# The row of maxima one step later in each turn of attention, and the later blocks of C in the fifth step

**Trace summary.** How to read it: one execution, slowest core, us unless ns; L and a number is a source line. 1 busy time by engine, 2 the same in 40 slices (tenths; PEclk the granted TensorE clock), 3 DMA queues, 4 the chain that set the end, 5 groups by cost and what they waited for, 6 DMA issues and landing times. The chain is left out here.

```text
span 3033.7 us, 49937 instructions
## 1 busy us (share of the span) xinstructions
PE 2770.1 (91%) x16000; PEld 1523.7 (50%) x16000; DVE 2326.8 (77%) x4431; ACT 2398.5 (79%) x4985; POOL 2266.0 (75%) x1681
## 2 busy tenths in 40 slices
PE   4478777789999999999999988999999999999988
PEld 2122222345555555555555545666666666666553
DVE  6599999979989999999998976555555555555549
ACT  4455454469999999999999986999999999999940
POOL 1399999959999999899999984666666666666630
PEclk7799999989999999999999998999999999999989
DMA  2466666345555555555555530000000000000000
GB/s 80 127 170 161 160 160 166 120 106 130 136 128 134 130 132 132 130 131 131 134 130 132 129 84 1 1 1 1 1 1 1 1 1 1 1 1 1 1 1 32
DMA packets 67256, 244.06 MB, mean 80 GB/s; under 512 B 12337, under 2 KB 23601, under 8 KB 66482
## 3 DMA queue, kind: packets, MB, share of 16 engines
q1 hardware_dynamic: 66994, 240.87, 31.8%
HBM read 234.93 MB, written 5.90 MB: 79 GB/s over the span
## 5 line engine op out<-in xcount | busy, mean ns | idle before, releaser
L1227 POOL TENSOR_TENSOR p_lo<-p,p_hi 128x768 f16<-128x768 f32 x864 | 1420.6, 1644 | 452.2 <-ACT p L1044 451.1
L1115 DVE TENSOR_REDUCE max_parts<-max_ps 128x1 f32<-128x384 f32 x1728 | 943.2, 551 | 551.3 <-PE max_ps L834 523.3
L1043 ACT ACTIVATE p_hi<-s_ps,escale 128x384 f16<-128x384 f32 x1728 | 1014.7, 587 | 154.6 <-PE s_ps L820 87.9
L1044 ACT ACTIVATE p<-s_ps,escale 128x384 f32<-128x384 f32 x1728 | 1009.7, 584 | 0.0
L834 PE MATMUL max_ps<-xT_hi,q_hi 128*128 128x384 f16 x1728 | 568.7, 330 | 13.4 <-DVE max_parts L1115 10.9
L818 PE MATMUL s_ps<-q_hi,xT_hi 128*128 128x384 f16 x1728 | 565.9, 327 | 1.2 <-ACT p L1044 1.1
L853 PE MATMUL pv_ps<-p_hi,tok_hi 128*128 128x384 f16 x1728 | 563.8, 326 | 3.0 <-POOL p_lo L1227 0.7
L819 PE MATMUL s_ps<-q_lo,xT_hi 128*128 128x384 f16 x1728 | 564.3, 327 | 0.0
L820 PE MATMUL s_ps<-q_hi,xT_lo 128*128 128x384 f16 x1728 | 564.2, 327 | 0.0
L855 PE MATMUL pv_ps<-p_hi,tok_lo 128*128 128x384 f16 x1728 | 563.3, 326 | 0.0
L854 PE MATMUL pv_ps<-p_lo,tok_hi 128*128 128x384 f16 x1728 | 563.3, 326 | 0.0
(11 more groups left out here) (218 smaller groups left out, 3046.5 us busy)
## 6 DMA issues: line engine op xcount, KB each, us to landing
rows<-rows_dram SPq DMA_DIRECT2D x384, 384.0 KB, 5.1
dx_rows<-rows_dram SPq DMA_DIRECT2D x256, 256.0 KB, 4.2
dx_rows<-rows_dram SPq DMA_DIRECT2D x64, 128.0 KB, 3.0
xin<-in_xin SPq DMA_DIRECT2D x1, 2304.0 KB
xres<-in_xin SPq DMA_DIRECT2D x2, 1152.0 KB, 7.1
out<-out_sb SPq DMA_DIRECT2D x8, 256.0 KB, 2.0
wqkvT<-in_wqkvT SPq DMA_DIRECT2D x1, 1536.0 KB, 6.5
rows_dram<-delta SPq DMA_DIRECT2D x2, 576.0 KB, 5.6
```

Source lines behind the costliest of these rows:

```text
L1043: nc.scalar.activation(p_hi[:, n % PR, j, :], src, ACT.Exp, scale=sc).then_inc(exp_hi, 1)
L1044: nc.scalar.activation(p32[:, n % PR, j, :], src, ACT.Exp, scale=sc).then_inc(exp_in, 1)
L1115: nc.vector.tensor_reduce(mxp[:, M % 2, i, c:c + 1], mps[:, n % 2, 0:W], AX.X, ALU.max).then_inc(mx_part, 1)
L1227: nc.gpsimd.tensor_tensor(p_lo[:, n % PR], p32[:, n % PR], p_hi[:, n % PR], ALU.subtract).then_inc(lo_in, 1)
```

**Starting point.**

| | us |
|---|---|
| median of 3 runs | 3042.75 |
| lowest, highest | 3040.26, 3045.19 |
| the profiled execution's own time | 3035.5 |
| span of the profile | 3033.7 |
| busy: PE, DVE, ACT, POOL | 2770.1, 2326.8, 2398.5, 2266.0 |
| 870 to 1750 us (attention with the scan), busy PE, DVE, ACT, POOL | 868.47, 804.93, 832.14, 806.50 |
| 1850 to 2820 us (attention alone), busy PE, DVE, ACT, POOL | 964.14, 544.35, 874.06, 646.56 |

**Reference program.**

```python
# layer 0, per direction
delta = jax.nn.softplus(xt @ Wd + bd); Bm = xt @ WB; Cm = xt @ WC
dA = jnp.exp(delta[..., None] * A)
dBx = (delta * xt)[..., None] * Bm[:, :, None, :]
_, h = jax.lax.associative_scan(combine, (dA, dBx), axis=1)
y = jnp.einsum('bldn,bln->bld', h, Cm) + Dp * xt
...
# layer 1, attention: 2 batches, 2304 tokens of 128, 8 heads of 128
scores = jnp.einsum('bhid,bhjd->bhij', q, k) * d ** (-0.5)
A = jax.nn.softmax(scores, axis=-1)
z = jnp.einsum('bhij,bhjd->bhid', A, v)
return z.transpose(0, 2, 1, 3).reshape(B, N, h * d) @ w_out + b_out
```

**Change tried.** The row of maxima is written by TensorE, and taken by ScalarE, in the step kp 8 of a turn and not in kp 7. The blocks of C after the first are made and copied in kp 4 of each eighth turn, not in kp 8: their wait is now for the sum of y (`y_in`) and not for the row of maxima, and the wait for their copy (`c_in`) stands before the output of kp 5 and not before the projection of the next turn.

```diff
-ROW_AT = 7
+ROW_AT = 8
+C_AT = 4
@@ project
-                if scan and T > 0 and T % TU == 0:
-                    pe.wait_ge(c_in, T // TU + 1)
@@ output
                 if scan:
                     pe.wait_ge(y_in, T)
+                    if T % TU == TU - 1:
+                        pe.wait_ge(c_in, T // TU + 2 if T + 1 < NF else NC)
@@ TensorE, in each step
                     if scan and kp == 2 and is_turn(T - 1):
                         sum_y(T - 1)
+                    if scan and kp == C_AT and T % TU == TU - 1 and T + 1 < NF:
+                        pe.wait_ge(y_in, T)
+                        rows_c(T // TU + 1, misc)
                     if kp == OUT_AT and is_turn(T - 1):
                         output(T)
                     if kp == ROW_AT and is_turn(T + 1):
                         max_row(T)
-                    if scan and kp == KP - 1 and T % TU == TU - 1 and T + 1 < NF:
-                        pe.wait_ge(row_in, T + 2)
-                        rows_c(T // TU + 1, misc)
```

**After the run.**

| | before | after |
|---|---|---|
| median, us | 3042.11 | 3031.95 |
| lowest, highest | 3039.33, 3045.19 | 3028.94, 3040.11 |
| runs | 14 | 14 |
| span of the profile | 3033.7 | 3028.5 |

The account below looks back on a forecast made before the run. The prediction took TensorE to set the pace in both attention stages; 3042.75 us less about 8 us, all from 48 turns with the scan (7 to 10.5 us) and nothing from the second stage, gave 3034.5 us, range 3029 to 3041.

Parts of the forecast that it names:

- TensorE paces the stages, and a wait taken from it reaches the end: Both attention stages: TensorE's matmuls follow at 0.16 us while ScalarE and VectorE wait for it; time taken there shortens the whole.
- With the scan, 0.15 to 0.22 us a turn, 7 to 10.5 us: First attention stage, row of maxima: moving it one step later removes TensorE's wait for max_neg in 48 turns.
- The lower bound: Stage with the scan: 0.15 us a turn, the row's cost there 0.54 us against 0.39 us in the stage without scan.
- The upper bound: Stage with the scan: 0.22 us a turn, from TensorE's listed wait for max_neg, 7.3 us in 33 turns.
- a wait at the maxima of the eighth step: TensorE reaches them 0.5 us sooner and waits for VectorE's reduction; gain shrinks to 0 to 3 us; within 0.2% had 0.32.
- Nothing in attention alone: Second attention stage, without the scan: the row costs 0.39 us, VectorE isn't late, so the change removes nothing.
- The blocks of C only move, at no cost or gain: C blocks, a few matmuls and copies made five times: they only move; the new wait should find their copy done.
- ScalarE could take the row too late for the projection: TensorE waits 0.1 us or more in each of 96 turns, some 10 us, giving 3045 us; slower had chance 0.06.

**Why the prediction was right in its time and wrong in two of its steps.**

The prediction was 3034.5 us, in a range of 3029 to 3041 us; measured were 3031.95 us. A turn below is the work on one block of 384 queries, 48 of them in each of the two attention stages, in nine steps; max_neg is the negated maximum of a block, three numbers a partition, from which TensorE writes the row.

**The main cause.** In every turn TensorE, which paces both attention stages, waited at the row of maxima for VectorE's max_neg: 0.38 us with the scan and 0.22 us in attention alone. One step later max_neg has long been there, and the row costs only its own 0.17 us. But VectorE is still busy with max_neg and what stood ahead of it, and its next reduction comes late too: the maxima of the eighth step now wait 0.26 and 0.10 us for it. So the waits fell by 0.12 us a turn and the turns by 0.10 us (23.95 to 23.85 and 22.03 to 21.93 us), 9.6 us in 96 turns; measured were 3042.11 to 3031.95 us. The wait wasn't removed; about a third with the scan and half alone was. Moving only the row gave the same turns (but for the five that make C), moving only C gave nothing (3041.13 us, ratio 1.0000).

**TensorE paces the stages, and a wait taken from it reaches the end.** Right. Each shortening of its waits showed in the turn within 0.02 us, down to 23.68 and 21.82 us in the kernel with another negation and another order of the reductions (3015.01 us).

**With the scan, 0.15 to 0.22 us a turn, 7 to 10.5 us.** Wrong in size: 0.10 us a turn, near 5 us. Two things were off. First, the wait itself was larger than either bound, 0.38 us. The lower bound subtracted, as the row's own cost, 0.39 us taken from the other stage, where the row costs 0.17 us and 0.22 us are waiting. The upper bound came from the list of waits. It counts idle time from the modelled end of the matmul ahead, 0.33 us after its start, while the next matmul can start 0.16 us after it. So the list has 0.22 us where 0.38 us were lost (PE, before):

```profile
1200.21 0.33 PE L855 MATMUL pv_ps<-p_hi,tok_lo 128*128 128x384 f16 x1
1200.76 0.33 PE L786 MATMUL misc_ps<-ident,max_neg 128*128 128x128 f16 x3 [0.22 <-DVE max_neg L1123]
```

Second, and this is the step that failed: the part given back was named in the prediction, as a wait at the maxima of the eighth step, but as a risk and not as a term. It was worked out for the second pair of matmuls and reduction in that step (maxima near 1202.0 us, a reduction from 1201.45 us). The first pair is the one that waits, and the trace before holds its numbers (VectorE, then PE):

```profile
1200.52 0.54 DVE L1115 TENSOR_REDUCE max_parts<-max_ps 128x1 f32<-128x384 f32 x1
...
1201.41 0.33 PE L834 MATMUL max_ps<-xT_hi,q_hi 128*128 128x384 f16 x1
```

Without the row and its wait (0.55 us) these maxima would be due at 1200.86 us. The reduction ends at 1201.06 us, and in the trace after, the maxima start 0.07 us behind its end (1202.75 to 1202.82). That makes 0.27 us of waiting; 0.26 were measured, once in each turn.

**Nothing in attention alone.** Wrong; about half the gain came from there (22.03 to 21.93 us a turn, 48 turns). The step that failed was to take a stretch of 0.39 us, in front of the row and in it, for the row's bare cost, on the ground that VectorE isn't late in that stage. It looks so: the list of waits names no engine there ("issue"), and VectorE is busy 544 us of 970. But the timeline of VectorE has max_neg late: with its three elements a partition it lasts 0.97 us and ends 0.03 us after GpSimd's subtraction of 1.64 us, in each of 40 turns. With the negation done by a tensor_reduce, nothing else changed, max_neg lasts 0.17 us, the row follows in the old step with no gap, and the turn falls from 22.03 to 21.82 us; the kernel took 3024.75 us. With the tensor_scalar kept but made one step earlier, when GpSimd is idle in that stage, it lasts 0.17 us too and the turn is again 21.82 us. So this wait was GpSimd's hold on one small instruction. The Trainium skill, "SBUF — State Buffer", section "Who interferes with whom", says that a tensor_scalar in a two-port mode and a GpSimd instruction exclude each other for the whole instruction, and that a tensor_reduce never takes the shared ports; the traces agree with both: begun while GpSimd's subtraction ran, the tensor_scalar lasted until that had ended (0.97 us, and 1.33 us where it began earlier in it), and tensor_reduces beside the same subtraction took 0.16 and 0.17 us. That the instruction ran in a two-port mode is not shown by a trace here.

That the sum came near, about 8 us forecast against 10.2 timed and 9.6 from the turns, is luck: the two errors cancel, too much in one stage and nothing in the other.

**The blocks of C only move, at no cost or gain.** Right, and the reason they had to move is worth having: with C left behind the row in the ninth step, TensorE waits up to 1.2 us for ScalarE to empty the bank, the turns with C last 25.93 in place of 24.43 us, and the kernel takes 3038.27 us.

**ScalarE could take the row too late for the projection, the risk named on the other side.** It didn't: no wait of the projection for that copy shows in the trace after; two half steps of matmuls, 1.14 us each, lie between.

**What is left with the scan.** The reduction queued behind the output's additions, the whole maxima and max_neg. With the negation as a tensor_reduce, which isn't held, 0.20 us of waiting were left in front of the maxima; with the reduction put first as well, 0.04 us at two places, and the turn was 0.10 us shorter (23.78 to 23.68 us).

**What to carry to other kernels.**

Before a wait is priced, look at what the waiting instruction's producer did in the same microsecond, in each stage apart: a stretch that the waits call "issue" may still be a late operand. When a consumer is moved away from a late producer, ask which other result stands behind the same producer in its queue and when it is wanted; count that as a term, since the wait goes there. If a tiny instruction on VectorE ends each time just after an instruction of GpSimd that began before it, suspect a hold; here another form of it was worth more than its place, 13 us in the turns (17.6 timed) where the move gave 9.6 (10.2 timed).

**What the runs showed of the hardware.**

- A tensor_scalar of three elements a partition (float32 to float16, SBUF to SBUF) lasted 0.97 us beside a GpSimd tensor_tensor of 1.64 us that had begun 0.69 us before it, and 1.33 us beside one begun 0.33 us before; both ended 0.03 us after it. The same tensor_scalar with GpSimd idle took 0.17 us, and so did a tensor_reduce of the same three elements with negate beside the tensor_tensor.
- Since the hold lasted to the end of GpSimd's instruction, the moment of issue set its price: making max_neg one step earlier lengthened it from 0.23 to 1.33 us with the scan and shortened it from 0.97 to 0.17 us alone.
- Three 128x128 matmuls with their weight loads cost TensorE 0.16 to 0.17 us in all when nothing waited, as much as one 128x384 matmul in the same stream, though each weight load alone lasted 0.10 us.
